# ScalarE takes two of four first norms a chunk, and the feed-forward norms run two rounds ahead

### What does this kernel compute?

```python
def layernorm(x): return (x - x.mean(-1)) / sqrt(x.var(-1) + 1e-5)

def attn(x):                                   # x is layernorm(x0)
    xc = causal_depthwise_conv(x, w4, b)       # 4 taps
    r = sigmoid(xc @ Wr.T + br); i = sigmoid(xc @ Wi.T + bi)
    a = sigmoid(log_a) ** (8 * r)
    b = sqrt(clip(1 - a * a, 1e-6)) * (i * xc)
    log_A = clip(cumsum(log(clip(a, 1e-7))), -80)
    h = exp(log_A) * cumsum(b * exp(-log_A))   # over the tokens
    return rmsnorm(h @ out_w.T) * norm_w

def ffn(x):                                    # x is layernorm(x1)
    xp = x shifted by one token
    xr = mu_r * x + (1 - mu_r) * xp;  xk = mu_k * x + (1 - mu_k) * xp
    k = square(relu(xk @ W_k.T))
    return sigmoid(xr @ W_r.T) * (k @ W_v.T)

x1 = x0 + layernorm(attn(layernorm(x0)))
out = x1 + layernorm(ffn(layernorm(x1)))
```

### What was edited?

From chunk 2 on, tiles 2 and 3 of each chunk are normalised by ScalarE (`norm1`, after the first gate's sigmoids) and tiles 0 and 1 by VectorE, later than before: after the statistics of tiles 2 and 3, ahead of the scans. GpSimd makes the shift that ScalarE's form needs. The squares carry the factor 1/D in their input scale, so `q_scale` loses one operation, and it and `ln3_rstd` and `ln4_rstd` do more of their operations before they wait for the squares. In the feed-forward stage the loops start at round 3, and rounds 3 to 7 prepare the residual, norm and transposes of the round after next (c+2) where the loop before prepared the next one (c+1); round 2 prepares both 3 and 4, in code written out ahead of the loop. The transposes of round 1 are issued before two loads that they followed.

```diff
+        def by_act(c, s):
+
+            return c >= 2 and s >= 2
+
+        def wait_ln1(on, c, s):
+
+            if by_act(c, s):
+                on.wait_ge("ln1a", 2 * (c - 2) + s - 1)
+            else:
+                on.wait_ge("ln1", SUB * c + s + 1 if c < 2 else 2 * SUB + 2 * (c - 2) + s + 1)
...
-                    on.wait_ge("ln1", SUB * (c - 1) + s + 1)
+                    wait_ln1(on, c - 1, s)
...
             for c in range(1, NCH):
-                if c + 2 < NCH:
-                    for s in range(SUB):
-                        load_q(c + 2, s)
-                for s in range(2):
+                for s in range(SUB):
                     store_y(c - 1, s)
                     if c + 2 < NCH:
                         load_X(c + 2, s)
                 if c == 1:
                     for s in range(SUB):
                         transpose_t3(2, s)
-                for s in range(2, SUB):
-                    store_y(c - 1, s)
+                    for s in range(SUB):
+                        load_q(4, s)
+                if c == 2:
+                    for s in range(SUB):
+                        transpose_t3(3, s)
+                if c >= 2:
+                    if c + 3 < NCH:
+                        for s in range(SUB):
+                            load_q(c + 3, s)
                     if c + 2 < NCH:
-                        load_X(c + 2, s)
-                if c >= 2 and c < LAST:
-                    for s in range(SUB):
-                        transpose_t3(c + 1, s)
+                        for s in range(SUB):
+                            transpose_t3(c + 2, s)
...
-                ts(tmp[:, 0, i:i + 2], mv[:, i:i + 2, 1], 1.0, LN_EPS)
-                end(rs1[:, i:i + 2], tmp[:, 0, i:i + 2], mhalf[:, 0:2], ALU.pow, "rs1")
+                g.tensor_scalar(tmp[:, 0, i:i + 2], mv[:, i:i + 2, 1], 1.0, LN_EPS, ALU.mult, ALU.add
+                                ).then_inc(S["gst"], 1)
+                step[0] += 1
+                if by_act(c, 2 * pr):
+                    g.tensor_scalar(tmp[:, 1, i:i + 2], mv[:, i:i + 2, 0], -1.0, 0.0, ALU.mult, ALU.add
+                                    ).then_inc(S["gst"], 1)
+                    step[0] += 1
+                    tt(rs1[:, i:i + 2], tmp[:, 0, i:i + 2], mhalf[:, 0:2], ALU.pow)
+                    end(nb1[:, i:i + 2], tmp[:, 1, i:i + 2], rs1[:, i:i + 2], ALU.mult, "rs1")
+                else:
+                    end(rs1[:, i:i + 2], tmp[:, 0, i:i + 2], mhalf[:, 0:2], ALU.pow, "rs1")
...
             def ln4_rstd(c, s):
                 i = SUB * c + s
                 n = i + 1
-                on.wait_ge("v", i + 1)
+                on.wait_ge("v", n)
                 ts(tmp[:, 1, i:n], va[:, i:n], -1.0 / D, 0.0)
                 tt(tmp[:, 2, i:n], tmp[:, 1, i:n], tmp[:, 1, i:n], ALU.mult)
-                on.wait_ge("sv", i + 1)
-                ts(tmp[:, 3, i:n], vq[:, i:n], 1.0 / D, LN_EPS)
-                tt(tmp[:, 4, i:n], tmp[:, 3, i:n], tmp[:, 2, i:n], ALU.subtract)
+                ts(tmp[:, 3, i:n], tmp[:, 2, i:n], -1.0, LN_EPS)
+                on.wait_ge("sv", n)
+                tt(tmp[:, 4, i:n], tmp[:, 3, i:n], vq[:, i:n], ALU.add)
                 tt(rs4[:, i:n], tmp[:, 4, i:n], mhalf[:, 0:1], ALU.pow)
                 tt(tmp[:, 5, i:n], tmp[:, 1, i:n], rs4[:, i:n], ALU.mult)
                 end(nb4[:, i:n], tmp[:, 5, i:n], kmq[:, i:n], ALU.subtract, "rs4")
...
             ln4_rstd(0, 0)
+            q_scale(2)
             ln4_rstd(0, 1)
             ln4_rstd(0, 2)
             ln4_rstd(0, 3)
-            q_scale(2)
             ln3_rstd(2)
             ln4_rstd(1, 0)
-            ln4_rstd(1, 1)
-            for c in range(2, NCH):
+            q_scale(3)
+            for s in range(1, SUB):
+                ln4_rstd(1, s)
+            ln3_rstd(3)
+            q_scale(4)
+            ln4_rstd(2, 0)
+            ln3_rstd(4)
+            ln4_rstd(2, 1)
+            for c in range(3, NCH):
                 ln4_rstd(c - 1, 2)
-                if c == 2:
-                    q_scale(3)
                 ln4_rstd(c - 1, 3)
-                if c < LAST:
-                    ln3_rstd(c + 1)
-                ln4_rstd(c, 0)
                 if c + 2 < NCH:
                     q_scale(c + 2)
+                    ln3_rstd(c + 2)
+                ln4_rstd(c, 0)
                 ln4_rstd(c, 1)
...
-                a.activation(junk[i][:, 0:src.free_size()], src, AF.Square, bias=0.0, scale=1.0,
+                a.activation(junk[i][:, 0:src.free_size()], src, AF.Square, bias=0.0, scale=1.0 / 32.0,
                              accum_out=acc).then_inc(S[sem], 1)
+
+            def norm1(c, s):
+
+                i = SUB * c + s
+                on.wait_ge("rs1", 2 * c + s // 2 + 1)
+                if c == 2:
+                    on.wait_ge("pt", SUB + s + 1)
+                else:
+                    on.wait_ge("tr1%d" % s, 16 * (c - 2))
+                a.activation(ln1[:, s, :], xin[:, s, :], AF.Identity, bias=nb1[:, i:i + 1],
+                             scale=rs1[:, i:i + 1]).then_inc(S["ln1a"], 1)
...
-                if c == 3:
-                    for s in range(SUB):
-                        square_o(0, s)
-                if c == 5:
-                    square_q(0, 0)
-                    square_q(0, 1)
-                if c == LAST - 1:
-                    square_q(0, 2)
-                    square_q(0, 3)
+                if c >= 1 and c < LAST:
+                    norm1(c + 1, 2)
+                    norm1(c + 1, 3)
+                if c in (3, 4):
+                    square_o(0, 2 * (c - 3))
+                    square_o(0, 2 * (c - 3) + 1)
+                if c in (5, 6):
+                    square_q(0, 2 * (c - 5))
+                    square_q(0, 2 * (c - 5) + 1)
...
+            for c in range(3, NCH):
                 square_v(c - 1, 3)
-                if c > 2:
-                    norm4(c - 1, 1)
-                relu(c, 0)
-                if c == 2:
-                    norm4(1, 2)
-                    relu(2, 1)
-                    norm4(1, 3)
-                if c < LAST:
-                    square_x2(c + 1, 0)
-                    square_x2(c + 1, 1)
-                    square_x2(c + 1, 2)
-                if c > 2:
-                    relu(c, 1)
-                if c < LAST:
-                    square_x2(c + 1, 3)
-                if c > 2:
-                    norm4(c - 1, 2)
-                relu(c, 2)
-                if c > 2:
-                    norm4(c - 1, 3)
-                relu(c, 3)
+                norm4(c - 1, 1)
                 if c + 2 < NCH:
                     square_o(c + 2, 0)
                     square_o(c + 2, 1)
-                sig_f(c, 0)
-                if c < LAST:
-                    for s in range(SUB):
-                        norm3(c + 1, s)
-                sig_f(c, 1)
+                relu(c, 0)
+                norm4(c - 1, 2)
                 if c + 2 < NCH:
                     square_o(c + 2, 2)
                     square_o(c + 2, 3)
-                sig_f(c, 2)
+                relu(c, 1)
+                norm4(c - 1, 3)
                 if c + 2 < NCH:
                     square_q(c + 2, 0)
                     square_q(c + 2, 1)
-                sig_f(c, 3)
-                square_v(c, 0)
+                relu(c, 2)
                 if c + 2 < NCH:
                     square_q(c + 2, 2)
                     square_q(c + 2, 3)
+                relu(c, 3)
+                for s in range(SUB):
+                    sig_f(c, s)
+                if c + 2 < NCH:
+                    square_x2(c + 2, 0)
+                    square_x2(c + 2, 1)
+                    square_x2(c + 2, 2)
+                    square_x2(c + 2, 3)
+                square_v(c, 0)
                 square_v(c, 1)
+                if c + 2 < NCH:
+                    norm3(c + 2, 0)
+                    norm3(c + 2, 1)
+                square_v(c, 2)
                 norm4(c, 0)
-                square_v(c, 2)
+                if c + 2 < NCH:
+                    norm3(c + 2, 2)
+                    norm3(c + 2, 3)
...
                     if c < LAST:
                         ln1_stats(c + 1, 2)
                         ln1_stats(c + 1, 3)
+                        ln1_norm(c + 1, 0)
+                        ln1_norm(c + 1, 1)
                     mul_u(c - 1, 0)
                     mul_u(c - 1, 1)
-                    for m in range(4):
-                        scan_h(c - 1, m)
-                    if c < LAST:
-                        ln1_norm(c + 1, 2)
-                        ln1_norm(c + 1, 3)
-                    for m in range(4, KC):
+                    for m in range(KC):
                         scan_h(c - 1, m)
...
-                if c + 2 < NCH:
-                    ln1_norm(c + 2, 0)
-                    ln1_norm(c + 2, 1)
...
-            for c in range(2, NCH):
+            for c in range(3, NCH):
                 evict_v(c - 1, 3)
-                if c == 2:
```

(243 more changed lines are left out.)

### Where does the old version spend its time?

How to read it: one execution, slowest core, us unless ns; L and a number is a source line. 1 busy time by engine, 2 the same in 40 slices (tenths; PEclk the granted TensorE clock), 3 DMA queues, 4 the chain that set the end, 5 groups by cost and what they waited for, 6 DMA issues and landing times.

```text
span 820.9 us, 13047 instructions; the slowest of 8 cores (812.0 to 820.9 us)
## 1 busy us (share of the span) xinstructions
PE 713.4 (87%) x4192; PEld 321.4 (39%) x4192; DVE 606.1 (74%) x818; ACT 570.3 (69%) x705; POOL 205.1 (25%) x402
## 2 busy tenths in 40 slices
PE   1897899999999998999997598967897979989994
PEld 1443344444444443444443243423343434334441
DVE  5579999989999999959982666837658486583824
ACT  2459686888888787899855496583684947657534
POOL 3102010010202015010031253721716327072504
PEclk9999999999999999999999799989999999999998
DMA  9990728462342725289469439092562906505112
GB/s 191 226 201 1 180 103 187 149 145 87 86 138 86 155 103 131 102 190 168 131 184 235 94 91 268 24 291 46 197 164 59 286 14 231 128 29 127 52 52 103
DMA packets 80179, 111.51 MB, mean 136 GB/s; under 512 B 57840, under 2 KB 57840, under 8 KB 79472
## 3 DMA queue, kind: packets, MB, share of 16 engines
q1 hardware_dynamic: 78240, 98.10, 42.1%
q0 software_dynamic: 1872, 12.58, 9.4%
HBM read 76.06 MB, written 33.55 MB: 134 GB/s over the span
## 4 chain that ended last, share of the span: by engine, by line
PE 26%; DVE 25%; issue 17%; POOL 10%; ACT 9%; DMA 6%; SPq 5%; DVEq 1%; POOLq 0%; ACTq 0%
PE PS L467 13%; PE PS L498 11%; DVE gb L1041 6%; SPq L221 5%; POOL tmp L324 3%; DVE bnst L970 3%; DMA ln1F<-ln 3%; POOL rs L324 3%; POOL tmp L335 3%; ACT junk L621 3%; DVE qt L1053 2%; DVE dq L1011 2%; DVE ln L1074 2%; DVE xc L1080 2%; DVE ln L983 2%
## 5 line engine op out<-in xcount | busy, mean ns | idle before, releaser
L467 PE MATMUL PS<-xc,w_a 128*128 128x512 bf16 x1024 | 236.5, 393 | 38.6 <-DVE ob L1121 21.1
L467 PEld LDWEIGHTS PS<-xc,w_a 128*128 128x128 bf16 x1024 | 102.1, 101 | 171.4 <-issue 61.0
L498 PE MATMUL PS<-w_c,hb 128*128 128x512 bf16 x512 | 115.3, 384 | 1.1 <-DVE hb L1041 0.8
L467 PE MATMUL PS<-xc,w_b 128*128 128x512 bf16 x512 | 112.5, 379 | 3.7 <-ACT r L638 3.7
L621 ACT ACTIVATE junk<-ob 128x1024 bf16<-128x1024 f32 x32 | 33.6, 1050 | 88.1 <-DVE ob L1121 88.1
L1003 DVE TENSOR_TENSOR_SCAN ub<-r,ub,c 128x512 f32<-128x512 bf16 x64 | 82.2, 1284 | 7.2 <-DVE r L997 1.2
L335 POOL TENSOR_SCALAR tmp<-mv 128x2 f32<-128x2 f32 x16 | 11.4, 713 | 257.6 <-DVE mv L973 257.6
L467 PEld LDWEIGHTS PS<-xc,w_b 128*128 128x128 bf16 x512 | 49.8, 98 | 63.6 <-issue 4.6
L498 PEld LDWEIGHTS PS<-w_c,hb 128*128 128x128 bf16 x512 | 49.5, 99 | 64.0 <-issue 8.1
L621 ACT ACTIVATE junk<-qt 128x1024 bf16<-128x1024 f32 x64 | 67.1, 1058 | 8.9 <-DMA qt<-y 8.0
L498 PE MATMUL PS<-fvd,dq 128*128 128x512 bf16 x256 | 66.5, 383 | 5.3 <-ACT qt L694 5.3
(11 more groups left out here) (111 smaller groups left out, 1110.9 us busy)
## 6 DMA issues: line engine op xcount, KB each, us to landing
y<-ob SPq DMA_DIRECT2D x60, 512.0 KB, 3.7
xin<-x SPq DMA_DIRECT2D x44, 512.0 KB, 6.8
qt<-y SPq DMA_DIRECT2D x32, 512.0 KB, 6.3
ub<-x SPq DMA_DIRECT2D x12, 512.0 KB, 7.9
gb<-x SPq DMA_DIRECT2D x8, 512.0 KB, 6.9
w_a<-wr POOLq DMA_DIRECT2D x4, 512.0 KB, 10.4
w_b<-wi POOLq DMA_DIRECT2D x4, 512.0 KB, 20.8
w_c<-ow POOLq DMA_DIRECT2D x1, 2048.0 KB, 21.0
```

Source lines behind the costliest of these rows:

```text
L467: mm = pe.matmul(bank(m if b is None else b), w[:, (m * KC + k) * 128:(m * KC + k + 1) * 128], act[:, k, :], start=(k == 0), stop=(k == KC ...
L498: mm = pe.matmul(bank(b + half), act[:, k, s * 128:(s + 1) * 128], rhs(k, half * 512), start=(k == 0), stop=(k == KC - 1))
```

### How long did it take before?

| | us |
| --- | --- |
| median of 3 runs | 821.33 (820.97 to 821.53) |
| profiled execution, its own time | 823.03 |
| its span, slowest core | 820.9 (all cores 812.0 to 820.9) |
| PE busy in the span | 713.4 (87%) |
| DVE busy | 606.1 (74%) |
| ACT busy | 570.3 (69%) |
| POOL busy | 205.1 (25%) |

### Faster or slower?

Run time went down by 3.6%.

The changed kernel took 791.91 us (791.0 to 792.31, 4 runs) against 821.15 us (820.28 to 821.53): the ratio is 0.9644, with a 95% interval of 0.9627 to 0.9661. The profiled execution has a span of 790.8 us; its slowest core is core 7, as before, so the two traces are compared core for core.

What follows compares the result with a forecast made beforehand. VectorE was taken to pace attention, with TensorE close behind, and a loop from residual to mix the feed-forward rounds. 821.3 - 8 - 16 + 4 = 801 us, 8 times in 10 between 788 and 817.

Steps and rivals of the forecast that it cites:

- The attention term: Attention stage: VectorE sets the pace; 2.3 us a chunk freed, 1.4 us kept, over six chunks 8 us.
- the count of chunks: Attention stage: the estimated 1.4 us a chunk was counted over six chunks, 8 us.
- the removed wait: Attention stage: moving the other pair of norms behind later statistics can remove VectorE's 0.80 us wait for GpSimd.
- The feed-forward loop: Feed-forward stage: residual, square, scale, norm, transposes, difference and mix take 49.5 us a round; two rounds ahead give a round's slack.
- The gain of a round: Feed-forward rounds 4 to 7: each comes near TensorE's own 42.8 us and keeps 4 us, 16 us together.
- The price of the lead: Feed-forward round 2: preparing two rounds at once costs 4 us.
- the way to a slower kernel, at 833 us: Feed-forward: late last norms delay key-product evictions; five rounds grow 4 us each, less attention's 8 us; chance of slower 0.12.
- The shorter GpSimd chains: Feed-forward rounds: their gain was counted within the 4 us a round, with no separate size.

### Why the time fell by more than was forecast

The time fell by 29 us where 20 were forecast, mainly because TensorE lost all of its idle time in feed-forward rounds 4 to 7: they took 41.4 us each instead of 43 to 50, a gain of 22.9 us where 16 were forecast. The change has three parts, measured here one put on top of the other: the shorter GpSimd chains alone bring the time to 0.9938 of before; with the attention part as well it is 0.9775; with the feed-forward order too it is 0.9644. In microseconds of about 821 that is 5, 13 and 11. The split depends on the order: the chains with the feed-forward order, but without the attention part, give 0.9772, so that the feed-forward order is then worth 14 us and the attention part 10 or 11. Whichever of the two comes second brings about 3 us less, which is at the edge of what the intervals can tell apart.

**The attention term was right in its cause and nearly in its size, but it left out chunk 1.** It said that VectorE paces the chunks, that a pair of norms less and a wait less free 2.3 us a chunk, and that TensorE, close behind, lets 1.4 be kept in six chunks: 8 us. The stretch of these six chunks, 2 to 7, shortened from 276.5 to 269.5 us on the slowest core, 7.0 us, and by 7.8 us on the mean of the eight cores. The step that failed is the count of chunks and the share of the removed wait. Chunk 1 gained too: chunk 2 began 4.15 us earlier on the slowest core, of which 0.9 us were there at the start of chunk 1, and 2.4 us earlier on the mean of the cores. And the moved pair gave nothing in chunks 2 to 7: with that pair put back in its old place, where VectorE waits for GpSimd again, the stretch took 268.6 us. What this kernel lost, 2.6 us in all, lies ahead of chunk 2, which began 3.0 us later on the mean of the cores; why the place matters there was not tried. At the first feed-forward product the gain of the change was 11.1 us. With the whole attention part put back the kernel took 801.67 us, 10 us more than the changed one.

**The feed-forward loop was named rightly.** It was said that rounds are paced by residual, square, scale, norm, transposes, difference and mix, each made one round ahead, and that two rounds ahead give that loop slack. With only the transposes of rounds 3 to 7 left out of the kernel before, every order kept, its rounds fell from 49.5 to 41.44 us. That kernel is also rid of the transposes' transfers, but the changed kernel issues them all, and its rounds 4 to 6 take 41.44 us as well. The slack is less than the whole round that was forecast: in each of these rounds VectorE still waits 4.2 to 4.9 us for the transposes. It is enough because the mix for the next key product ends 16 to 22 us ahead of that product. In the kernel before it ended 3.6 us ahead, and the product then waited for an eviction that stands behind the mix on VectorE. Difference and mix in the changed kernel, for the key product that starts at 695.63 us (timeline):

```profile
663.52 2.30 DVE L1142 TENSOR_TENSOR ln<-ln1F 128x4096 bf16<-128x4096 bf16 x1 [4.32 <-DMA ln1F<-ln]
...
676.28 2.30 DVE L1151 TENSOR_TENSOR xc<-xc,ln1F 128x4096 bf16<-128x4096 bf16 x1
```

**The gain of a round was undersized.** The forecast kept 4 us in each of rounds 4 to 7, toward 42.8 us as TensorE's own time. All of the idle time went, and 42.8 us was too long: it was worked out from a window in which the granted clock was 0.96. The same three products took 43.76, 42.08 and 43.55 us of busy time in three rounds of the kernel before, at a granted clock of 0.97, 1.00 and 0.97, and 41.44 us at 1.00 in the changed kernel (windows, first before, then changed: length, then busy us of PE, PEld, DVE, ACT, POOL, granted clock, DMA share, GB/s):

```profile
570.37:619.91 49.54, 43.76 (x193) 18.90 (x194) 32.70 (x51) 33.27 (x48) 19.82 (x42) 0.97 0.49 149
619.91:670.12 50.21, 42.08 (x192) 18.48 (x193) 32.72 (x51) 33.28 (x48) 19.50 (x42) 1.00 0.49 147
670.12:719.64 49.52, 43.55 (x193) 18.81 (x194) 32.73 (x51) 33.27 (x49) 19.52 (x42) 0.97 0.52 149
```

```profile
612.75:654.19 41.44, 41.44 (x193) 18.78 (x192) 32.45 (x50) 33.93 (x49) 15.41 (x42) 1.00 0.61 179
654.19:695.63 41.44, 41.44 (x193) 18.80 (x192) 32.48 (x50) 34.44 (x50) 20.18 (x43) 1.00 0.45 135
695.63:737.07 41.44, 41.44 (x193) 18.80 (x192) 23.21 (x34) 21.53 (x26) 13.18 (x42) 1.00 0.25 77
```

The first 16 key products of the first two rounds before show where the clock was lost: after a wait of 4.25 us they took 5.30 us, and one round later, after 3.30 us, 3.61 us.

```profile
570.37:575.67 5.30, 5.30 (x16) 1.90 (x16) 5.04 (x11) 3.23 (x6) 3.89 (x7) 0.68 0.00 0
619.91:623.52 3.61, 3.61 (x16) 1.46 (x16) 3.51 (x9) 3.23 (x6) 2.48 (x5) 1.00 0.00 0
```

So part of a stage's "busy" time was lost clock, 1.5 to 1.7 us in two of the three rounds, and went with the idle time. The other 0.6 us (42.08 against 41.44) went at a clock of 1.00 on both sides: the 64 products of a stage take 13.98 us in one run, and 3.61 and 10.52 with a wait in between. The Trainium skill, page "TensorE: Matmul & The Clock Gate", section on the HAM clock gate, states that the gate follows how busy TensorE has been and knows two levels, 1.2 and 2.4 GHz. The traces agree in part: the granted clock was 1.00 through the rounds without idle time and below it in two of the three rounds with idle time, but the third, with 8.1 us of idle time, kept 1.00. Rounds 4 to 7 gained 22.9 us, where 16 were forecast.

**The price of the lead was undersized too, and lay elsewhere.** Preparing two rounds at once was put at 4 us in round 2, without a row to work it out from. Round 2 became shorter, from 57.0 to 50.5 us, and rounds 1 and 3 longer, from 47.0 to 52.9 and from 49.5 to 56.2 us. Against a kernel that keeps the rest of the change but has the old feed-forward order, rounds 1 to 3 take 159.7 instead of 148.7 us, 11 us; against the kernel before, with its longer chains, 6.2 us. At the end of round 1 TensorE waits 6.4 us for the mix of round 2, where it waited 2.8 us before; why was not tried. In round 3 it waits 8.1 us for evictions of the value product that stand behind the mixes and residuals of later rounds on VectorE, and 7.0 us for ScalarE to evict the key product. That eviction began at 581.51 us, though its products were done at 561.7; norms and squares of other rounds stood ahead of it (timeline, ScalarE):

```profile
575.00 2.36 ACT L763 ACTIVATE ln<-ub,nb,rs 128x1024 bf16<-128x1024 f32 x2
...
578.30 1.23 ACT L796 ACTIVATE ob<-ob,nb,rs 128x1024 f32<-128x1024 f32 x1
...
581.51 1.00 ACT L773 ACTIVATE dq<-PS 128x1024 bf16<-128x1024 f32 x1
```

The 7.0 us are the mechanism that was named as the way to a slower kernel, at 833 us: norms of a later round ahead of the last norms, and the evictions of the key product late. It held in a round that builds the lead, and vanished in the steady rounds. The wait for VectorE was not named.

**The shorter GpSimd chains were not given a term of their own.** They were counted within the rounds. Alone they brought the kernel before to 815.23 us, and without them the changed kernel took 797.63 us instead of 791.91 us; in the changed kernel the loss lies in rounds 1 and 3 (1.7 and 3.2 us), and rounds 4 to 7, where TensorE waits for next to nothing, lost 0.7 us together.

The sum, by the traces of before and after: 11.1 us instead of 8 up to the first feed-forward product, 2.2 us where nothing was forecast in round 0 (0.9 on the mean of the eight cores), a loss of 6.2 us instead of 4 in rounds 1 to 3, and 22.9 us instead of 16 in rounds 4 to 7. That makes 30 us instead of 20; the undersized gain of the steady rounds is the largest part of the difference.

### What carries over to other kernels?

When in-order engines pass a chain of small steps from round to round, look for the wait that closes the loop, here the transposes ahead of the shifted difference, and cut it alone: a kernel that does so, even on the data of the round before, shows what a longer lead can give (41.4 us a round) before the reordering is written. A lead has to be paid for in the rounds that build it, and that price belongs in the sum as a term of its own. Take the lower bound of a bottleneck engine from a stretch at full granted clock, not from its busy time in a stretch with gaps.

### What did the runs show of the hardware?

Small GpSimd operations depend on what VectorE does beside them. The same operations on 128x1 tiles in the kernel before, first while VectorE was idle (it ended an addition at 685.24 us and began the next at 687.05 us), then while it added the residual (timeline):

```profile
685.92 0.19 POOL L324 TENSOR_TENSOR tmp<-tmp 128x1 f32<-128x1 f32 x1
686.27 0.19 POOL L335 TENSOR_SCALAR tmp<-vq 128x1 f32<-128x1 f32 x1 [0.16 <-POOL tmp L324]
686.61 0.19 POOL L324 TENSOR_TENSOR tmp<-tmp 128x1 f32<-128x1 f32 x1
...
729.90 1.28 DVE L1062 SCALAR_TENSOR_TENSOR ub<-qt,kk,ub 128x1024 f32<-128x1024 f32 x1
730.19 1.05 POOL L335 TENSOR_SCALAR tmp<-vq 128x1 f32<-128x1 f32 x1 [0.16 <-POOL tmp L324]
...
731.11 1.28 DVE L1062 SCALAR_TENSOR_TENSOR ub<-qt,kk,ub 128x1024 f32<-128x1024 f32 x1
731.38 1.05 POOL L324 TENSOR_TENSOR tmp<-tmp 128x1 f32<-128x1 f32 x1
```

From start to start it is 0.35 us against 1.19 us, and each slow one ends about 0.05 us after VectorE's operation. So do all 37 operations on 128x1 tiles, roots left aside, that from 440 us on began while VectorE ran an f32 operation with two operands in SBUF (`mul_q`, `add_x2`, `add_y`). The 27 that began beside `evict_v`, one of whose operands lies in PSUM (`PS`), took 0.19 us, as on an idle VectorE:

```profile
770.37 1.22 DVE L1121 SCALAR_TENSOR_TENSOR ob<-PS,w_c 128x1024 f32<-128x1024 f32 x1
770.62 0.19 POOL L335 TENSOR_SCALAR tmp<-va 128x1 f32<-128x1 f32 x1 [0.68 <-DVE ob L1121]
770.95 0.19 POOL L324 TENSOR_TENSOR tmp<-tmp 128x1 f32<-128x1 f32 x1
```

The Trainium skill, page "SBUF — State Buffer", section "SBUF: two separate sides", states that VectorE and GpSimd share a pair of ports that is held as an exclusive lock for a whole instruction, so that the other one blocks, where VectorE's operation runs in a two-port mode or has two SBUF inputs. The trace agrees on both sides: a wait to the end of VectorE's instruction beside two SBUF inputs, and none beside an input from PSUM. The chains of six to eight such operations are thus long where VectorE runs residuals and last norms. That fits the 0.5 to 1.8 us that the shorter chains took off rounds 1 to 6 of the kernel before, but no run took this wait away alone.
